# Semaphore credits and clears on four engines, and triangle weights loaded in phase 1, in a four-layer kernel on one Trainium2 core

## The diff under test

- `credit` and `clear` deal their semaphores over POOL, VectorE, ACT and SP, a quarter each.
- The triangle layer's weights block goes. Its credits (now on four engines) and the row mask on VectorE make up the one block ahead of the loop.
- The 17 weight transfers move into phase 1, after load(1), and so into the loop over b: they are issued in each of the two batches.
- The multiplication of W1 by b2 and the two VectorE operations move to the head of phase 2, ahead of its first step, in each batch too.
- The global layer's credits move into its weights block, a half on POOL and a half on ACT, and its credit block goes.

```diff
+def quarter(sems, n):
+    return list(sems)[n::4]
+def credit_share(eng, sems, n):
+    for sem in quarter(sems, n):
+        eng.sem_inc(sem, CREDIT)
+def clear_share(eng, sems, n):
+    for sem in quarter(sems, n):
+        eng.sem_clear(sem)
 def credit(nc, sems):
     with nc.Block() as block:
         @block.gpsimd
         def _(pool):
-            for sem in sems:
-                pool.sem_inc(sem, CREDIT)
+            credit_share(pool, sems, 0)
+        @block.vector
+        def _(dve):
+            credit_share(dve, sems, 1)
+        @block.scalar
+        def _(act):
+            credit_share(act, sems, 2)
+        @block.sync
+        def _(sp):
+            credit_share(sp, sems, 3)
...
# triangle_layer: the block at line 199 goes, and in place of credit(nc, s.values()):
+        with nc.Block() as block:
+            @block.gpsimd
+            def _(pool):
+                credit_share(pool, s.values(), 0)
...
+            @block.vector
+            def _(dve):
+                credit_share(dve, s.values(), 3)
+                for i in range(2):
+                    ins = nc.vector.tensor_reduce(row_mask[:, i:i + 1],
+                                                  eye.rearrange("p (g i q) -> p i g q", g=4, i=2)[:, i], AX_XY, ALU.add)
+                ins.then_inc(mask_made, 1)
+                dve.wait_ge(mask_made, 1)
...
# phase 1, SP:
                     load(Step(half, 1), 1)
+                    load_weights(sp)
                     with sp.Fori(0, GROUPS // 2 - 1) as i:
...
-                    sp.wait_ge(weights_in, 16 * WEIGHTS)
+                    sp.wait_ge(weights_in, (b + 1) * (16 * WEIGHTS))
...
# phase 2, TensorE:
+                    for f in range(FC):
+                        for k in range(KC):
+                            mm = nc.tensor.matmul(psum[:, Z, f:f + 1], w1[:, k, f * P:f * P + P], b2[:, k:k + 1],
+                                                  start=(k == 0), stop=(k == KC - 1))
+                    mm.then_inc(b1_mm, 1)
                     single_steps(pe, body)
...
# phase 2, VectorE:
+                    dve.wait_ge(b1_mm, b + 1)
+                    nc.vector.tensor_tensor(b1[:, :], b1[:, :], psum[:, Z, 0:FC], ALU.subtract).then_inc(b1_made, 1)
+                    nc.vector.tensor_tensor(agg_b[:, :], agg_b[:, :], b2[:, :], ALU.add).then_inc(b_made, 1)
+                    dve.wait_ge(b1_made, b + 1)
+                    dve.wait_ge(b_made, b + 1)
                     pair_steps(dve, body)
...
# global_layer, in the weights block, in place of credit(nc, s.values()):
+            @block.gpsimd
+            def _(pool):
+                credit_share(pool, s.values(), 0)
+                credit_share(pool, s.values(), 1)
+            @block.scalar
+            def _(act):
+                credit_share(act, s.values(), 2)
+                credit_share(act, s.values(), 3)
```

More of the change, by code:

```diff
@@ L102, in _ @@
         def _(pool):
-            for sem in sems:
-                pool.sem_clear(sem)
+            clear_share(pool, sems, 0)
+        @block.vector
+        def _(dve):
+            clear_share(dve, sems, 1)
+        @block.scalar
+        def _(act):
+            clear_share(act, sems, 2)
+        @block.sync
+        def _(sp):
+            clear_share(sp, sems, 3)
 def settle(eng, sem):
@@ L198, in triangle_layer @@
         WEIGHTS = 17
[L199 to L234, removed]
         names = ("qkv_in", "rows_in0", "rows_in1", "cols_in0", "cols_in1", "diag_zero", "xT_mm", "rowT_copy",
@@ L246, in triangle_layer, with _ @@
         s = {k: sem(k) for k in names}
-        credit(nc, s.values())
+        with nc.Block() as block:
+            @block.gpsimd
+            def _(pool):
+                credit_share(pool, s.values(), 0)
+            @block.scalar
+            def _(act):
+                credit_share(act, s.values(), 1)
+            @block.sync
+            def _(sp):
+                credit_share(sp, s.values(), 2)
+            @block.vector
+            def _(dve):
+                credit_share(dve, s.values(), 3)
[4 more added lines that the diff above has]
+                dve.wait_ge(mask_made, 1)
         rows_in, cols_in = (s["rows_in0"], s["rows_in1"]), (s["cols_in0"], s["cols_in1"])
@@ L281, in load, with load_weights @@
                                              ).then_inc(cols_in[g.slot], 16)
+                    def load_weights(sp):
+                        for dst, src in ((wv1, w["Wv1"]), (w1, w["W1"]), (w2, w["W2"])):
+                            sp.dma_start(dst[:, :, :], src.rearrange("(k p) n -> p k n", p=P)).then_inc(weights_in, 16)
+                        wo_rows = w["Wo"].rearrange("(k q g) n -> g q k n", k=REGIONS, g=4)
+                        for g in range(4):
+                            for i in range(2):
+                                rows = slice(32 * g + 16 * i, 32 * g + 16 * i + 16)
+                                sp.dma_start(wo[rows, :, :], wo_rows[g]).then_inc(weights_in, 16)
+                        for dst, src in ((agg_g, w["ln_agg_g"]), (agg_b, w["ln_agg_b"]), (b1, w["b1"]), (b2, w["b2"])):
+                            sp.dma_start(dst[:, :], src.rearrange("(k p) -> p k", p=P), allow_slow_non_contiguous=True).then_inc(weights_in, 16)
+                        for dst, src in ((out_g, w["ln_out_g"]), (out_b, w["ln_out_b"])):
+                            sp.dma_start(dst[:, :], src.rearrange("(a n) -> a n", a=1).to_broadcast([P, E])).then_inc(weights_in, 16)
                     half = b * (GROUPS // 2)
@@ L896, in global_layer @@
         wvT, bv_rows = xnT, qT_out[0]
+        names = ("x_in0", "x_in1", "xn_out0", "xn_out1", "q_out0", "q_out1", "stats", "mean", "variance", "root", "rstd",
+                 "centred", "scaled", "xn_ready", "xT_mm", "xT_copy", "qk_mm", "v_mm", "q_copy", "k_sum", "k_high", "k_low", "v_sum", "v_high", "v_low",
+                 "qT_in0", "qT_in1", "res_in0", "res_in1", "res_ready", "scores_mm", "scores_copy",
+                 "chunk_max", "row_max", "neg_max", "exp_ready", "total", "inv_ready", "pT_mm", "pT_high", "pT_copy", "q_high", "q_low",
+                 "pv_mm", "y_ready", "y_out0", "y_out1",
+                 "settled", "sp_settled")
+        s = {k: sem(k) for k in names}
         with nc.Block() as block:
@@ L942, in _ @@
                 dve.wait_ge(bp_total, 1)
[L944 to L951, removed]
         x_loaded, xn_stored, q_stored = ((s[k + "0"], s[k + "1"]) for k in ("x_in", "xn_out", "q_out"))
```

2 lines of the change are left out of this document (added).

## The computation

```
layer 0, 2 (triangle, H=8, d=32):
  q,k,v1,v2 = x@Wq, x@Wk, x@Wv1, x@Wv2
  att = softmax_l(einsum('bilhd,bljhd->biljh', q, k) / sqrt(d))
  h   = LN(x + einsum('biljh,bilhd,bljhd->bijhd', att, v1, v2) @ Wo) * ln_agg_g + ln_agg_b
  out = LN(relu(h@W1 + b1)@W2 + b2 + h) * ln_out_g + ln_out_b
layer 1 (global): xn = LN(x)*gamma + beta; attention over all 4096 tokens;
  out = xn + (softmax(q k^T * scale) v) @ Wp + bp
layer 3 (conv): 3x3 depthwise convolution without its centre tap, plus x
```

## Where the time went without the edit

| | |
|---|---|
| median of 3 runs | 5114.2 us (5111.48 to 5121.49) |
| the profiled execution's own time | 5109.28 us |
| its span, first to last instruction | 5107.6 us |
| mean granted TensorE clock | 0.965 |
| TensorE busy | 4717.0 us, 92% |
| VectorE, ACT, POOL busy | 68%, 50%, 44% |

### Its profile

How to read it: one execution, slowest core, us unless ns; L and a number is a source line. 1 busy time by engine, 2 the same in 40 slices (tenths; PEclk the granted TensorE clock), 3 DMA queues, 4 the chain that set the end, 5 groups by cost and what they waited for, 6 DMA issues and landing times. The chain is left out here.

```text
span 5107.6 us, 210897 instructions
## 1 busy us (share of the span) xinstructions
PE 4717.0 (92%) x87600; PEld 4048.9 (79%) x87600; DVE 3492.3 (68%) x5697; ACT 2556.8 (50%) x6424; POOL 2226.1 (44%) x1165
## 2 busy tenths in 40 slices
PE   7899989999958999999789999997899989899966
PEld 6788867888845999999569999996788877788866
DVE  3688854888834666666546666663688864788866
ACT  4676646676612333333223333333666746676633
POOL 0599950999933000000320000000499970899930
PEclk9999999999978999999899999998999999999988
DMA  2000011000012000000210000002100012000012
GB/s 80 24 24 24 24 40 52 22 24 24 23 55 69 16 15 15 15 15 12 66 48 16 15 15 15 13 12 70 33 24 24 24 32 60 21 24 24 24 55 86
DMA packets 183401, 162.51 MB, mean 32 GB/s; under 512 B 23472, under 2 KB 178608, under 8 KB 183216
## 3 DMA queue, kind: packets, MB, share of 16 engines
q1 hardware_dynamic: 183216, 159.94, 10.3%
HBM read 109.53 MB, written 50.33 MB: 31 GB/s over the span
## 5 line engine op out<-in xcount | busy, mean ns | idle before, releaser
L812 POOL TENSOR_TENSOR tri_work<-tri_v,tri_work 128x1024 f32<-128x1024 f32 x768 | 1802.5, 2378 | 154.9 <-PE tri_psum L567 154.5
L736 DVE TENSOR_TENSOR tri_work<-tri_v,tri_psum 128x1024 f32<-128x1024 f32 x1280 | 1506.8, 1218 | 215.0 <-PE tri_psum L567 195.0
L567 PE MATMUL tri_psum<-tri_work 128*32 128x64 f32 x65536 | 1104.7, 221 | 39.4 <-issue 17.0
L567 PEld LDWEIGHTS tri_psum<-tri_work 128*32 128x32 f32 x65536 | 964.0, 110 | 197.2 <-issue 105.1
L1238 ACT ACTIVATE global_work<-global_psum 128x512 f32<-128x512 f32 x512 | 306.6, 599 | 1011.7 <-PE global_psum L1199 1011.7
L1313 POOL TENSOR_TENSOR global_work<-global_work,global_bp 128x256 f32<-128x256 f32 x64 | 46.4, 745 | 1576.1 <-DVE global_work L1270 1568.5
L1276 DVE TENSOR_REDUCE global_work<-global_work 128x1 f32<-128x512 f32 x512 | 349.2, 682 | 472.3 <-ACT global_work L1238 472.3
L1219 PE MATMUL global_psum<-global_v_high,global_pT_high 128*128 128x256 f32 x2048 | 610.2, 298 | 4.1 <-DVE global_pT_low L1294 4.1
L1219 PE MATMUL global_psum<-global_v_high,global_pT_low 128*128 128x256 f32 x2048 | 577.1, 282 | 0.0
L1219 PE MATMUL global_psum<-global_v_low,global_pT_high 128*128 128x256 f32 x2048 | 576.7, 282 | 0.0
L1199 PE MATMUL global_psum<-global_k_high,global_q_high 128*128 128x512 f32 x1024 | 421.4, 412 | 24.3 <-DVE global_q_low L1256 21.5
(11 more groups left out here) (140 smaller groups left out, 7815.9 us busy)
## 6 DMA issues: line engine op xcount, KB each, us to landing
tri_work<-in_x SPq DMA_DIRECT2D x192, 128.0 KB, 2.1
tri_work<-x SPq DMA_DIRECT2D x192, 128.0 KB, 2.0
x<-tri_work SPq DMA_DIRECT2D x128, 128.0 KB, 1.7
tri_work<-in_x SPq DMA_DIRECT2D x128, 64.0 KB, 2.2
global_work<-x SPq DMA_DIRECT2D x16, 512.0 KB, 4.2
xn<-global_work SPq DMA_DIRECT2D x16, 512.0 KB, 3.0
qT<-global_work SPq DMA_DIRECT2D x32, 256.0 KB, 2.1
global_work<-qT SPq DMA_DIRECT2D x64, 128.0 KB, 2.2
```

Source lines behind the costliest of these rows:

```text
L567: mm = nc.tensor.matmul(psum[32 * g:32 * g + 32, OW, region * N:region * N + N], v1_diag[:, c * 32:c * 32 + 32], src[:, at_ * N:at_ * N + ...
L736: nc.vector.tensor_tensor(prod_d[k % 2].rearrange("p (d j) -> p d j", d=CU), v2[:, c:c + CU, :], psum[:, A[n.slot], (c // D) * N:(c // D + ...
L812: nc.gpsimd.tensor_tensor(prod_p[k % 2].rearrange("p (d j) -> p d j", d=CU), v2[:, c:c + CU, :], a_sb[n.slot][:, h * N:(h + 1) * N].unsque ...
```

## Forecast, written ahead of the run

TensorE paces the kernel, but the change acts on seams where all engines stand at a barrier. Gains 36.8 + 10.0 + 4.1 + 0.8 = 51.7, less 0.8, give 50.9: 5114.2 becomes 5063.3 us, range 5055 to 5078.

## Timing with the edit

Faster: a run takes 0.95% less time than it did.

| | before | after |
|---|---|---|
| median, same chip, 5 runs each | 5115.68 us (5111.48 to 5121.49) | 5066.11 us (5062.9 to 5068.11) |
| the profiled execution's own time | 5109.28 us | 5065.89 us |
| its span | 5107.6 us | 5064.2 us |
| mean granted TensorE clock | 0.965 | 0.966 |

The ratio is 0.9905, 95% interval 0.9893 to 0.9916: faster by 49.6 us by the medians, by 43.4 by the two profiled executions. The forecast was 5063.3.

A forecast was written before the change was run, and what follows sets the result against it.

The forecast's parts named there:

- What bounds it: Whole kernel: TensorE paces it, busy 92% of 5107.6 us; the change can win only at seams where all engines stand at a barrier.
- Triangle heads: Start of both triangle layers: serial 21.1 and 20.7 us fall to 2.5 each, gaining 18.6 and 18.2, together 36.8.
- Clears and credits: Barrier blocks: 134 fewer clears in series gain 10.0 us; global credits gain 4.1, conv layer credits 0.8.
- dear increments: Rival, chance 0.08: increments cost 0.2 us on the new engines, so heads and clears give back 9: 5072.4.
- slower: Rival, chance 0.02: each of 78 serial instructions waits for a drain or acknowledgement; at 1.0 us each, 5134.8.
- The weights in phase 1: SP's program after load(1): 17 transfers delay later loads 8.3 us, but slack of 1.3 remains, so cost 0.
- late loads: Rival, chance 0.10: the 17 transfers slow load(2), or SP stalls, up to 1.5 us a head: 5069.3.
- The fold at phase 2's head: Four phase 2 heads: multiplying W1 by b2 there costs 0.2 us each, 0.8 in all; bounds -0.5 and +1.0.
- half-clock case: Phase 2's head: fold at half speed ends at 174.4, reciprocal 1.2 to 1.4 us late, costing about 1.0.
- half clock in the folds: Rival, chance 0.15: folds at phase 2's head cost 1.0 us in each of four heads, not 0.2: 5066.5.

## Review

### Why the prediction was right, and which term was not

**What bounds it** was right. The seams stood outside every engine's work, and what was taken out of them came off the time: 50.4 of 51.7.

**Triangle heads**: 18.6 forecast and measured for the first; the second, with its clears, 20.8 against 21.3. The first x transfer was forecast at 5.6 and stands at 5.60, the first transposes at 11.3 and stand at 11.22. After triangle 2's clears, whose last starts at 3445.6, the transfer follows at 3448.52, 2.9 later; 2.5 after the barrier was forecast, with 0.3 for the barrier. The global layer's stretch gave 7.4 of 7.5.

**Clears and credits** were right. The unknown was the price on the new engines, and 0.084 held for it: 0.06 to 0.09 for an increment, 0.05 to 0.1 for a clear. The clear blocks last 1.4, 1.2 and 1.3, where 1.2 was forecast. With that the rivals *dear increments* and *slower* fall: none of the 78 instructions comes near 0.2, far less 0.73.

**The weights in phase 1** cost nothing, as forecast, and the rival *late loads* did not come up: group 2 followed the first transposes by 19.15, and the four phase 1s are 0.7 longer in sum. That the slack was about 1 was shown by putting 8.03 on top, which gave 6.96 of wait. What the argument lacked is the price beyond the edge: a wait of that length takes the clock with it, so with seventeen more transfers each phase 1 cost 7.9 to 10.2, not 7.

**The fold at phase 2's head** is the step that failed, the term of 0.2 in each of four heads, 0.8 in all: it measured 0.90, 0.21, 0.43 and 0.76 by the first units, 2.3 in sum, and 0.74 a head over five traces (1.0 by the loop's first pass). "The clock still seems full when it starts" was true (1.00 in the window 151 to 152), but it was read as if the clock stayed full for 2.0. The prediction's own reading had it fall 0.7 after the fold's start. With 0.7 at the high clock and the rest at the low one, by its 2.0 and 3.6, the fold takes 0.7 + (1 - 0.7 / 2.0) x 3.6 = 3.0, an estimate that falls among the 2.44 to 3.13 of the first trace and the 2.44 to 3.55 of all five. The mechanism was the one named, and the order of the waits too: the copy of v1 stopped waiting for the memset and waits for TensorE. A second slip is in the half-clock case: the reciprocal would come at 174.4 + 0.7 = 175.1, which is 1.6 behind 173.5 and not 1.2 to 1.4, so the price of 1.0 was low; folds of 3.44 to 3.55 cost 1.22 to 1.33.

The rival *half clock in the folds* (chance 0.15) comes nearer to the heads than the sum does, and most folds ran partly at each clock. Its time, 5066.5, is 0.4 from the median of the first measurement, and the forecast's 5063.3 is 2.8 from it, but how close either came is partly luck: the tails added 3.1 in the first trace, and the same kernel gave differences of 49.6, 47.9 and 44.8 on three occasions.

The Trainium skill ("TensorE: Matmul & The Clock Gate", Part 1, What's actually happening) says that the moment at which the clock changes isn't tied to the kernel and varies from run to run. This case agrees: the fold took 3.13 in the first batch of one trace and 3.47 in that of another.

**What no term held.** The tail of phase 2 varies by up to 3 a batch with the clock (61.0 to 64.2 without filler), and in the first trace it cost 3.1 against that of before. The half-clock product at the end of the last batch is such a case; first after, then before:

```profile
4866.00 3.61 PE L631 MATMUL tri_psum<-tri_w,tri_work 128*128 128x256 f32 x8 [1.23 <-ACT tri_work L695]
```

```profile
4907.27 1.99 PE L593 MATMUL tri_psum<-tri_w,tri_work 128*128 128x256 f32 x8 [1.24 <-ACT tri_work L652]
```

The range had 4 for "the difference between single runs and their median", which is about the size of this.

**Open.** The two kernels that keep the weights block have the shortest tails without filler (246.7, 247.6), all others 248.8 or more. With one trace each that may be chance; if it isn't, something of the change costs 2 or more in the tails, and no run here tells what. Why the other three runs of the kernel with filler in both places were 9 faster than its first profiled one isn't in a trace either. Nor was it tried to load the weights once for both batches.

### What to carry to other kernels

Look for what stands at a barrier with every engine idle. A row of semaphore instructions on one engine cost 0.05 to 0.1 us each here, whatever their printed duration, and was worth dealing over four engines. A weights block was worth moving behind the first loads of the loop, as what queues behind it on SP had about 1 us of slack for it; look for that slack first.

When work is put at the start of a phase, price it at TensorE's low clock unless a row shows the clock staying up for its whole length. The end of the phase before was the better place here: the fold took 1.95 there and 2.44 to 3.55 at the start of the next. Where short waits stand in a phase's tail and its products run at the low clock, filler matmuls in the waits are worth a try: they brought 11 to 12 here, where dealing credits and clears over four engines brought 16.8.

### What was not expected of the hardware

- The clock fell from 1.00 to 0.50 during the fold, while TensorE was busy all the time. It had been idle for 4.2 before the fold, and the kernel before, which is idle there throughout, lost the clock at about the same moment (0.9 and 1.0 after the memset's start in its first two heads, against 0.5 to 1.3 in the four of the changed one). Whether other work in the fold's place would have kept the clock up wasn't tried.
- The last product of phase 2, behind a wait of 1.2, ran in 1.99 in some batches and in 3.57 to 3.78 in others of the same kernel. Nine matmuls of filler for each of the last two steps took the tails from 249 to 240, over four batches.
- Filler in the head bought nothing: heads 280.3 with it and 280.1 and 282.2 without.
- In the loop between head and tail, the same 13 passes took 431.8 to 432.1 us in every batch of every trace.
